# Counts over a group's tiles accumulated on TensorE, fewer steps in the choice, and W1 folded and scaled earlier

## The edit

`rank` no longer leaves the running sums over the seven tiles to VectorE. Besides the product with the strictly earlier rows it adds, on TensorE, the counts of each earlier tile of the group into the later ones' columns (six products, on 48 down to 8 columns), and sums the seven tiles' counts into eight columns (seven products). VectorE then reads the places with one add and moves the base with another. The choice masks the best expert with one operation instead of three; the moments keep twice the mean, and the factor is taken in a later step. The fold of beta through W1 is made in two halves, behind the transposes of groups 11 and 12; VectorE scales W1 ahead of its last round instead of behind the tables.

```diff
@@ -1718,8 +1717,13 @@
                     if c >= 1:
                         pe.wait_ge(rank_read, 2 * c)
                     group = taken[:, :, :].rearrange("p t e -> p (t e)")
-                    pe.matmul(ps_rank[:, 0:CHUNK * EXPERTS], earlier[:, :], group, start=True, stop=True)
-                    pe.matmul(ps_total[:, 0:CHUNK * EXPERTS], s.ones[:, :], group, start=True, stop=True).then_inc(ranked, 1)
+                    pe.matmul(ps_rank[:, 0:CHUNK * EXPERTS], earlier[:, :], group, start=True, stop=False)
+                    for d in range(1, CHUNK):
+                        pe.matmul(ps_rank[:, d * EXPERTS:CHUNK * EXPERTS], s.ones[:, :], group[:, 0:(CHUNK - d) * EXPERTS],
+                                  start=False, stop=(d == CHUNK - 1))
+                    for i in range(CHUNK):
+                        mm = pe.matmul(ps_total[:, 0:EXPERTS], s.ones[:, :], group[:, i * EXPERTS:(i + 1) * EXPERTS], start=(i == 0), stop=(i == CHUNK - 1))
+                    mm.then_inc(ranked, 1)
 
                 def turn_rows(c):
                     if c >= 2:
@@ -1746,15 +1750,20 @@
                 mm.then_inc(router_psum, 1)
                 pe.wait_ge(consts, 8)
                 pe.wait_ge(router_set, 2 * C)
-                in_turn([rank, turn_rows], [1, 0], CHUNKS)
-                pe.wait_ge(s.experts_in, EXPERT_LOADS)
-                pe.wait_ge(router_set, 2 * C + 1)
-                for e in range(EXPERTS):
-                    for k in range(HC):
-                        for c in range(C):
-                            mm = pe.matmul(ps_fold[:, e * HC + k:e * HC + k + 1], s.w1[:, e, c * HID + k * P:c * HID + (k + 1) * P], beta_col[:, c:c + 1],
-                                           start=(c == 0), stop=(c == C - 1))
-                mm.then_inc(fold_psum, 1)
+                def fold_bias(c):
+                    k = c - (CHUNKS - 3)
+                    if k not in (0, 1):
+                        return
+                    pe.wait_ge(s.experts_in, EXPERT_LOADS)
+                    pe.wait_ge(router_set, 2 * C + 1)
+                    for e in range(k * EXPERTS // 2, (k + 1) * EXPERTS // 2):
+                        for h in range(HC):
+                            for m in range(C):
+                                mm = pe.matmul(ps_fold[:, e * HC + h:e * HC + h + 1], s.w1[:, e, m * HID + h * P:m * HID + (h + 1) * P], beta_col[:, m:m + 1],
+                                               start=(m == 0), stop=(m == C - 1))
+                    mm.then_inc(fold_psum, 1)
+
+                in_turn([rank, turn_rows, fold_bias], [1, 0, 0], CHUNKS)
 
             @block.vector
             def _(v):
@@ -1773,12 +1782,11 @@
                 def over_tiles(a):
                     return a.unsqueeze(1).to_broadcast(GE)
 
-                def moments_of(st, mean, var, tmp):
-                    then(v.tensor_tensor(mean, st[:, :, 1], st[:, :, 4], ALU.add))
+                def moments_of(st, twice_mean, var, tmp):
+                    then(v.tensor_tensor(twice_mean, st[:, :, 1], st[:, :, 4], ALU.add))
                     then(v.tensor_tensor(tmp, st[:, :, 1], st[:, :, 4], ALU.subtract))
                     then(v.tensor_tensor(var, st[:, :, 2], st[:, :, 5], ALU.add))
                     settle()
-                    then(v.tensor_scalar(mean, mean, 0.5, None, ALU.mult))
                     then(v.scalar_tensor_tensor(tmp, tmp, 0.25, tmp, ALU.mult, ALU.mult))
                     settle()
                     then(v.scalar_tensor_tensor(var, var, 1.0 / D, tmp, ALU.mult, ALU.add))
...
@@ -1803,7 +1811,7 @@
                     v.wait_ge(rooted, c + 1)
                     v.reciprocal(g[:, 3, :], g[:, 2, :]).then_inc(gat_scales, 1)
                     v.wait_ge(gat_scales, 2 * c + 1)
-                    v.scalar_tensor_tensor(g[:, 4, :], g[:, 0, :], -1.0, g[:, 3, :], ALU.mult, ALU.mult).then_inc(gat_scales, 1)
+                    v.scalar_tensor_tensor(g[:, 4, :], g[:, 0, :], -0.5, g[:, 3, :], ALU.mult, ALU.mult).then_inc(gat_scales, 1)
 
                 def join(c):
                     u = c % 2
...
@@ -1869,11 +1877,7 @@
                         then(v.tensor_tensor(picked[k][:, u, :, :], place[:, :, :], over_experts(lowest[:, u, k, :]), ALU.is_equal))
                         settle()
                         if k == 0:
-                            then(v.tensor_scalar(work2[:, :, :], picked[0][:, u, :, :], -1.0, 1.0, ALU.mult, ALU.add))
-                            settle()
-                            then(v.tensor_tensor(place[:, :, :], logits[:, u, :, :], work2[:, :, :], ALU.mult))
-                            settle()
-                            then(v.scalar_tensor_tensor(work[:, :, :], picked[0][:, u, :, :], -3e38, place[:, :, :], ALU.mult, ALU.add))
+                            then(v.scalar_tensor_tensor(work[:, :, :], picked[0][:, u, :, :], -3e38, logits[:, u, :, :], ALU.mult, ALU.add))
                             settle()
                     v.tensor_tensor(gap[:, u, :], best[:, 1, :], best[:, 0, :], ALU.subtract).then_inc(gap_ready, 1)
                     then(v.tensor_tensor(work[:, :, :], picked[0][:, u, :, :], picked[1][:, u, :, :], ALU.add))
@@ -1888,18 +1892,9 @@
                     v.wait_ge(ranked, c + 1)
                     v.tensor_tensor(place[:, :, :], ps_rank[:, 0:CHUNK * EXPERTS].rearrange("p (t e) -> p t e", e=EXPERTS),
                                     over_tiles(base[:, :]), ALU.add).then_inc(rank_read, 1)
-                    v.tensor_copy(running[:, 0, :, :], ps_total[:, 0:CHUNK * EXPERTS].rearrange("p (t e) -> p t e", e=EXPERTS)).then_inc(rank_read, 1)
+                    v.wait_ge(rank_read, 2 * c + 1)
+                    v.tensor_tensor(base[:, :], base[:, :], ps_total[:, 0:EXPERTS], ALU.add).then_inc(rank_read, 1)
                     v.wait_ge(rank_read, 2 * c + 2)
-
-                    then(v.tensor_copy(running[:, 1, 0, :], zeros[:, :]))
-                    for i in range(1, CHUNK):
-                        settle()
-                        then(v.tensor_tensor(running[:, 1, i, :], running[:, 1, i - 1, :], running[:, 0, i - 1, :], ALU.add))
-                    settle()
-                    then(v.tensor_tensor(place[:, :, :], place[:, :, :], running[:, 1, :, :], ALU.add))
-                    then(v.tensor_tensor(work2[:, 0, :], running[:, 1, CHUNK - 1, :], running[:, 0, CHUNK - 1, :], ALU.add))
-                    settle()
-                    then(v.tensor_tensor(base[:, :], base[:, :], work2[:, 0, :], ALU.add))
                     for k in range(2):
                         then(v.tensor_tensor(work[:, :, :], picked[k][:, u, :, :], place[:, :, :], ALU.mult))
                         settle()
@@ -1943,7 +1938,16 @@
                 v.wait_ge(consts, 8)
                 then(v.tensor_copy(base[:, :], region[:, :]))
 
+                def scale_weights():
+                    v.wait_ge(fold_psum, 2)
+                    v.tensor_tensor(s.b1T[:, :], s.b1T[:, :], ps_fold[:, 0:EXPERTS * HC], ALU.add).then_inc(folded, 1)
+                    for c in range(C):
+                        w = s.w1[:, :, c * HID:(c + 1) * HID]
+                        v.tensor_scalar(w, w, gamma_col[:, c:c + 1], None, ALU.mult).then_inc(folded, 1)
+
                 for n in range(CHUNKS + 2):
+                    if n == CHUNKS + 1:
+                        scale_weights()
                     if 1 <= n < CHUNKS:
                         divide(n)
                         gat_scale(n)
...
@@ -1999,12 +2003,6 @@
                 then(v.tensor_tensor(first_tile[:, EXPERTS % 2, :], first_tile[:, EXPERTS % 2, :], owner[0:1, 0, :], ALU.add))
                 settle()
                 then(v.tensor_scalar(s.adds_before[0:1, :], first_tile[:, EXPERTS % 2, :], float(EX_TILES), None, ALU.min))
-
-                v.wait_ge(fold_psum, 1)
-                v.tensor_tensor(s.b1T[:, :], s.b1T[:, :], ps_fold[:, 0:EXPERTS * HC], ALU.add).then_inc(folded, 1)
-                for c in range(C):
-                    w = s.w1[:, :, c * HID:(c + 1) * HID]
-                    v.tensor_scalar(w, w, gamma_col[:, c:c + 1], None, ALU.mult).then_inc(folded, 1)
 
 
 def flat(table, t, *cols):
```

More of the change, by code:

```diff
@@ L1485, in finish @@
         taken = sb("f_taken", GE)
-        running = sb("f_running", [P, 2, CHUNK, EXPERTS])
         base = sb("f_base", [P, EXPERTS])
@@ L1851, in ffn_scale @@
                     v.wait_ge(ffn_scales, 2 * c + 1)
-                    v.scalar_tensor_tensor(f[:, 5, :], f[:, 0, :], -1.0, f[:, 4, :], ALU.mult, ALU.mult).then_inc(ffn_scales, 1)
+                    v.scalar_tensor_tensor(f[:, 5, :], f[:, 0, :], -0.5, f[:, 4, :], ALU.mult, ALU.mult).then_inc(ffn_scales, 1)
                 def choose(c):
```

## What the kernel has to compute

```python
x = x + gnn(xn, edge_index, ...) + mix(xn, ...)
x = x + ffn(_layernorm(x), ...)

def ffn(x, gamma, beta, Wr, br, W1, b1, W2, b2):
    mu = jnp.mean(x, axis=-1, keepdims=True)
    var = jnp.mean(jnp.square(x - mu), axis=-1, keepdims=True)
    xn = (x - mu) * jax.lax.rsqrt(var + EPS) * gamma + beta
    logits = jnp.einsum('bsd,de->bse', xn, Wr) + br
    top_vals, top_idx = jax.lax.top_k(logits, K)          # K = 2 of E = 8
    w = jax.nn.softmax(top_vals, axis=-1)
    ...
    for e in range(E):
        h = jax.nn.gelu(jnp.einsum('bsd,dh->bsh', xn, W1[e]) + b1[e], approximate=False)
        y_e = jnp.einsum('bsh,hd->bsd', h, W2[e]) + b2[e]
        y = y + y_e * w_full[..., e, None]
```

## Where the time went without the edit

| what | us |
|---|---|
| median of 3 runs (lowest, highest) | 3707.94 (3705.17, 3711.06) |
| time of the profiled execution | 3700.39 |
| span of the profiled execution | 3698.7 |
| `finish`, roughly | 2400 to 2909 |
| VectorE busy in 2600:2700 | 87.26 |
| from one group to the next (moments of two groups start at 2660.24 and 2693.15) | 32.9 |
| TensorE busy in 2600:2700, granted clock 0.50 | 30.45 |
| GpSimd busy in 2600:2700 | 58.65 |
| VectorE's wait for the last group's logits, ahead of 2870.45 | 8.83 |
| VectorE's wait for a load of x, ahead of 2808.77 | 4.21 |
| last step of the tables ends | 2898.8 |
| last scatter issued by GpSimd ends | 2899.04 |
| last scaling of W1 ends | 2907.63 |
| first transfer of the experts' stage | 2909.04 |

### One profiled run, no edit

The page is one execution under the profiler, slowest core; times in us unless marked ns, Lnnn a source line. Parts: engine busy times, 40 slices in busy tenths (PEclk is TensorE's granted clock), DMA queues, the critical chain, the costliest instruction groups (busy, mean ns, idle before and its releaser), DMA issues. The chain is left out here.

```text
span 3698.7 us, 69685 instructions
## 1 busy us (share of the span) xinstructions
PE 2869.7 (78%) x17424; PEld 2353.9 (64%) x17425; DVE 2335.1 (63%) x6548; ACT 1238.6 (33%) x3867; POOL 2361.0 (64%) x2117
## 2 busy tenths in 40 slices
PE   6657788888888788788888888723323899999997
PEld 4535566666666566666666666512223799999997
DVE  6555555555555666666666667688888555555554
ACT  5612222333333222233333333245444133333332
POOL 3167777777777777777777777515556444444443
PEclk9879999999999999999999999955555799999999
DMA  7545555555555566566565666545555344444443
GB/s 258 211 124 146 151 150 148 147 150 148 149 154 150 143 167 168 163 169 168 165 173 169 168 170 169 141 134 168 176 187 199 96 71 71 70 71 71 69 71 53
DMA packets 384649, 529.66 MB, mean 143 GB/s; under 512 B 64276, under 2 KB 323559, under 8 KB 384218
## 3 DMA queue, kind: packets, MB, share of 16 engines
q0 software_dynamic: 114496, 265.49, 29.7%
q1 hardware_dynamic: 185112, 183.84, 17.2%
q10 hardware_dynamic: 84770, 77.19, 6.3%
HBM read 394.80 MB, written 132.72 MB: 143 GB/s over the span
## 5 line engine op out<-in xcount | busy, mean ns | idle before, releaser
L1108 POOL DMA_INDIRECT rows<-node_rows,index x1564 | 1697.6, 1085 | 480.6 <-issue 473.1
L1374 PE MATMUL ps_sum<-msg,hot 128*128 128x260 f32 x3904 | 1046.7, 414 | 14.8 <-DVE big L1205 1.9
L1374 PEld LDWEIGHTS ps_sum<-msg,hot 128*128 128x128 f32 x3904 | 745.4, 201 | 130.2 <-issue 3.0
L2099 POOL DMA_INDIRECT out_dram<-big x204 | 352.3, 1727 | 437.6 <-DVE big L2191 386.5
L1188 DVE TENSOR_TENSOR msg<-rows,msg 128x1024 f32<-128x1024 f32 x488 | 602.2, 1234 | 16.9 <-issue 2.7
L1257 ACT ACTIVATE e<-e 128x16 f32<-128x16 f32 x488 | 105.3, 216 | 1140.1 <-DVE e L1182 1132.0
L1355 PE MATMUL ps_hot<-ident_h,hotT 128*128 128x128 bf16 x1952 | 195.3, 224 | 339.3 <-DVE hotT L1164 337.0
L1661 POOL DMA_INDIRECT expert_in<-f_rows,f_slot x196 | 257.7, 1315 | 245.3 <-ACT f_rows L1704 188.4
L1355 PEld LDWEIGHTS ps_hot<-ident_h,hotT 128*128 128x128 bf16 x1952 | 130.5, 99 | 437.0 <-DVE hotT L1164 424.9
L2150 ACT ACTIVATE x_actT<-x_ps_hT,b1T 128x128 f32<-128x128 f32 x816 | 232.6, 368 | 523.6 <-PE x_ps_hT L2125 523.6
L2125 PEld LDWEIGHTS x_ps_hT<-x_rowsT,x_w_now 128*128 128x128 f32 x3264 | 397.8, 192 | 11.5 <-DVE x_w_now L2169 1.1
(11 more groups left out here) (291 smaller groups left out, 4219.4 us busy)
## 6 DMA issues: line engine op xcount, KB each, us to landing
targets<-dst_row SPq DMA_DIRECT2D x391, 128.0 KB, 3.3
big<-expert_in SPq DMA_DIRECT2D x204, 130.0 KB, 2.1
rows<-node_rows,index POOLq DMA_INDIRECT x1564
node_rows<-big SPq DMA_DIRECT2D x14, 924.0 KB, 4.8
turned<-rT SPq DMA_DIRECT2D x14, 896.0 KB, 4.6
area<-turned ACTq DMA_DIRECT2D x98, 128.0 KB, 2.8
queries<-area ACTq DMA_DIRECT2D x98, 128.0 KB
area<-queries ACTq DMA_DIRECT2D x98, 128.0 KB
```

The costliest lines, as they stand in the source:

```text
L1108: g.indirect_dma_start(rows[:, j, k, :], None, s.node_rows, bass.IndirectOffsetOnAxis(ap=index[:, b, j * G + k:j * G + k + 1], axis=0)).th ...
L1374: mm = pe.matmul(ps_sum[:, j % 2, 0:SUM], hot[:, j % MSGS, k * P:(k + 1) * P], msg[:, j % MSGS, k, :], start=(k == 0), stop=(k == G - 1))
L2099: g.indirect_dma_start(out, bass.IndirectOffsetOnAxis(ap=rows[:, j, D:D + 1].bitcast(I32), axis=0), outs[:, j, :], None, compute_op=ALU.ad ...
```

## On the chip

Slower: a run takes 1.1% more time than it did.

| | before | changed |
|---|---|---|
| median, us (6 runs each) | 3709.5 | 3750.55 |
| lowest to highest | 3705.17 to 3715.64 | 3746.06 to 3755.99 |
| span of the profiled execution | 3698.7 | 3746.5 |

The ratio is 1.011, with a 95% interval of 1.0096 to 1.0125: 41 us slower.

What follows compares the result with a forecast made beforehand. VectorE, busy 87.3 us of 100, was taken to set the pace where rows are routed. Terms +40 +5 -6 -3 +3 summed to about +39 us, giving 3747 us, range 3727 to 3762.

Steps and rivals of the forecast that it cites:

- groups: In the routing groups: each grows by a net 2.9 us, 14 groups by 40 us.
- hold-up by the fold: Behind group 12's transposes: the fold's second half, 13.7 us, holds up the rank products by about 5 us.
- end of the stage: At the routing's end: fold's wait and scaling leave the path, scatters then end the stage, 6 us come back.
- load wait: A 4.2 us wait for loads shrinks by 3 us.
- low clock: At the experts' start: TensorE, idle before, may start them at the low clock, 2 to 4 us.
- 14 fp32 products: Before VectorE's read of counts: 28 instructions take about 6.3 us instead of 1.1, so counts come 5.2 us later.
- What VectorE saves: In each group: 1.75 us between counts and places, 0.48 of the choice, 0.08 of the moments, together 2.3 us.
- The rival: In the products: shared `ones` need no new load, 0.1 us an instruction; kernel about 3699 us; chance of faster 0.08.

## Review

### Why the prediction was right, and which of its steps were not

The forecast was 3747 us, slower by some 39; measured were 3750.55 us, slower by 41. The main term and its mechanism held. By terms the forecast was +40 (groups), +5 (hold-up by the fold), -6 (end of the stage), -3 (a load wait), +3 (low clock); the traces show +38.2, +5.4, 0, -2.7 and +0.7, together 41.7 with the roundings. That the total came so near is in part luck: the 6 us that did not come back were mostly offset by the clock and the groups, which were put 2.3 and 1.8 us too high.

- **Main cause: 14 fp32 products between `taken` (the mask of chosen experts, which VectorE hands to TensorE) and VectorE's read of the counts.** The prediction priced them at 28 instructions of about 0.214 us, taken from products on eight columns and on one in the kernel before, so 5.2 us more a group. The trace shows 6.18 us from the start of the products to the read, instead of 1.14: 5.04 more. With the old ranking alone put back the kernel took 3709.96 us, so about 40 us hang on the ranking. With the products left where they are but made in bf16 it took 3694.27 us, under the kernel before (3707.97 in the same comparison).
- **What VectorE saves.** The running sums over the tiles were put at 1.75 us a group, the shorter choice and moments at 0.56; the rows show 1.75 (0.45 us from the read to the first use of the places, instead of 2.20), and 0.54, by the group of 32.36 us (32.90 before) that is left when the old ranking is put back alone. A middle group grew by 2.76 us; predicted were 2.9.
- **The rival, that products with the same stationary `ones` need no new load, fell.** In fp32 each instruction has its own load, 0.222 us from one to the next (14 in 3.11 us).
- **The hold-up by the fold.** The second half of the fold of beta, put between group 12's transposes and that group's ranking, was to hold the ranking up by about 5 us. With the fold and the scaling of W1 put back at the end, the step from the twelfth read of counts to the thirteenth took 25.96 us instead of 31.39: 5.4.
- **The load wait.** VectorE's one late wait for a load of x, 4.2 us, was to shrink by 3. It is gone from the changed kernel. The group that had it took 35.55 us before and 35.65 after, where the others grew by 2.76, so it had lengthened its group by 2.7 us.
- **The step that failed: that the fold's wait and the scaling, 9 us behind the tables, end the stage, and that without them the scatters, "landing some 3 us later", would end it 6 us sooner.** Nothing of this came back. The landing is no later than said: the data of the last scatter are over within 2 us. But the next stage starts 10 us after GpSimd's last scatter ends (10.0 before, 9.98 after), so in the kernel before the scatters already set its start, and the fold and the scaling lay inside that time. Two runs show it: seven more scatters moved the start by 9.2 us, and with the scaling put back at the end the stage started only 0.3 us behind it, where the kernel before left 1.4. What fills the 8 us between the last data and the start stays open.
- **A term mis-sized: the experts starting at the low clock**, 2 to 4 us in the prediction. TensorE's granted clock is 0.50 (1.2 GHz) from 2956 to 2968, 0.84 in the next 4 us and 1.00 from 2972; in the kernel before it was 0.50 in 2912:2916, 0.60 in 2916:2920 and 1.00 behind it. In both kernels TensorE had stood idle (11 us before, 37 after), and in both it began at the low clock, so most of that loss was there already. The stage from its first transfer to the end took 789.5 and 789.7 us in the two traces with 10 and 11 us of idling ahead of it, and 789.9 to 791.1 in the four with 37 to 46; the 0.7 us between before and after are no larger than the spread of these four.
- **The early fold and scaling as a whole cost time**: with them at the end and everything else as changed, the kernel took 3744.43 us, 6 us less by the medians and 4.9 by the traces.

### What to carry to other kernels

Work that is moved from a busy engine to an idle one is free only where nobody waits for it: here TensorE was busy 30 us of 100, but the moved work stands in a round trip, so its whole latency counts: 5.04 us a group, against 1.75 us of steps saved by it. Price small fp32 products by their instructions and loads, not by columns. Where the operands are zeros and ones, bf16 gives the same counts, and with it the changed kernel came out 14 us below the kernel before instead of 41 above. Before taking work off the end of a stage, look at the distance from each engine's last instruction to the next stage's first. Engines with the same distance in every trace are candidates for what sets the start; here the scatters and the tables both had it, and only making the scatters longer told which.

### What the runs showed of the hardware

- At the granted clock of 0.50, fp32 products on 8 to 48 columns followed each other at one pace, that of their loads: 0.222 us a load for 8 columns, 12 loads in 2.68 us for 48 down to 8 columns. bf16 products of the same shapes were 0.035 us apart, six times closer for each instruction, and there are two fp32 instructions to one of bf16.
- The Trainium skill, "TensorE: Matmul & The Clock Gate", section "Weight-path perf modes — Fast Weight Load (FWL) and DoubleRow", states that the fast weight load is on when 128 weights are loaded and their type is not fp32. The loads of `ones` at 0.222 us and of its bf16 copy at 0.035 us agree with such a divide. The section "LDWEIGHTS (loading the stationary operand)" puts a load at the columns divided by 1.2 in ns, an estimate of 107 ns for 128 columns. At the granted clock of 1.00, in the experts' stage of the kernel before, 16 fp32 loads took 1.97 us, 123 ns each, near that figure; at 0.50 they came 222 ns apart, and there the measurement decides.
- Between the end of GpSimd's last scatter and the first transfer of the next stage lie 10.0 (before), 9.98 (changed), 10.0 (old ranking), 10.0 (bf16) and 10.5 us (more scatters); with the fold and the scaling put back at the end it is 11.3 us, and 0.3 us from VectorE's last instruction.
